# Compact node order, a plain query store, a reordered tile join and feed-forward, and blocks in chunks of 7, 7, 7, 4 in a six-layer graph network

### What does this kernel compute?

```python
h = relu(layernorm(x))
x = x + L0(h)      # GAT, 8 heads; then elu, x + h, layernorm*gamma+beta, relu(ln @ W1 + b1) @ W2 + b2 + h
h = relu(layernorm(x))
x = x + L1(h)      # two transformer_conv, 4 heads, with edge features
h = relu(layernorm(x))
x = x + L2(h)      # dot-product attention, 4 heads, + x @ Wr + br
h = relu(layernorm(x))
x = x + L3(h)      # two GATv2, 8 heads, each followed by relu and layernorm*g+be

def transformer_conv(x, src, dst, edge_attr, Wq, bq, Wk, bk, Wv, bv, We, Wskip, bskip):
    q, k, v, e = x @ Wq + bq, x @ Wk + bk, x @ Wv + bv, edge_attr @ We   # then split in heads
    alpha = einsum('ehc,ehc->eh', q[dst], k[src] + e) / sqrt(C)
    expa = exp(alpha - segment_max(alpha, dst)[dst])
    attn = expa / (segment_sum(expa, dst)[dst] + 1e-16)
    return segment_sum(attn * (v[src] + e), dst) + x @ Wskip + bskip
```

### Which lines change?

- In the first stage each node's row of `er_tab` is widened from 8 to 272 floats: the 8 attention terms, two index columns (`part_i`, `node_id_i`), the features `x` and the normalized input. This row is scattered to compact order once. During the first sweep `x_sb`, `res` and the two columns are loaded back from it, and `src_col` is rewritten with the compact number of each source, which comes with the gathered row. From then on all node tables are in compact order.
- Other stages store `q_rows` with a plain DMA per chunk; the scatters on GpSimd are gone.
- Before the output, `x_sb` is scattered back to node order (12 blocks in the stage before the last, 13 in the last) and loaded again.
- `tiles()` transposes the maxima first, scans straight from PSUM without copies, computes `take` before `keep`, and puts the joining of the maxima and denominators between the large operations.
- In the feed-forward stage gamma and beta are folded into `w1` and `b1`, ScalarE does the normalization, PSUM takes eight outputs, the additions are done four blocks at a time, and the exponentials and roots of the next chunk stand inside the feed-forward of this one.
- Chunks are 7, 7, 7, 4 in all stages that join tiles, but for the one with the feed-forward, where they stay 4, 7, 7, 7, as in the first.

```diff
-        self.er_tab = dram("er_tab", [NP + P, 8])
+        self.er_tab = dram("er_tab", [NP + P, 16 + 2 * D])
+        self.node_tab = dram("node_tab", [NP, D])
...
+                if kind == "gat":
+                    for t, lo, hi in ((order, 8, 10), (pl.x_sb, 16, 16 + D), (pl.res, 16 + D, 16 + 2 * D)):
+                        sp.dma_start(t[:, :, :], pl.er_tab[0:pl.NP, lo:hi].rearrange("(b p) w -> p b w", p=P)
+                                     ).then_inc(order_loaded, 16)
...
+                    nt = tiles_of(n)
+                    v.tensor_copy(pl.src_col[:, i * G:i * G + nt], rows[u][:, 0:nt, D + H + 1])
...
     edges = [0] + [FIRST_CHUNK + -(-(NB - FIRST_CHUNK) * c // (CHUNKS - 1)) for c in range(CHUNKS)]
+    if merge and after != "ffn":
+        edges = [NB - e for e in reversed(edges)]
...
+                    if out is not None:
+                        sp.wait_ge(x_scattered, 16 * NB)
+                        sp.dma_start(pl.x_sb[:, :, :], pl.node_tab.rearrange("(b p) c -> p b c", p=P)).then_inc(x_loaded, 16)
...
+                        if not gat:
+                            sp.dma_start(pl.q_tab[lo * P:hi * P, :].rearrange("(b p) w -> p b w", p=P), q_rows[:, lo:hi, :]
+                                         ).then_inc(stored, 16)
...
+                    for b in range(*leaving):
+                        pool.indirect_dma_start(out=pl.node_tab, out_offset=bass.IndirectOffsetOnAxis(
+                            ap=pl.node_c_i[:, b:b + 1], axis=0), in_=pl.x_sb[:, b, :], in_offset=None
+                            ).then_inc(x_scattered, 16)
...
-                if proj:
+                if proj and gat:
+                    pool.wait_ge(x_copied, 16)
                     for c, (lo, hi) in enumerate(chunks):
-                        if gat:
-                            rows_ready(pool, c)
+                        rows_ready(pool, c)
                         for b in range(lo, hi):
-                            if not gat:
-                                pool.wait_ge(written, (b + 1) * len(groups))
-                            pool.indirect_dma_start(out=q_tab, out_offset=bass.IndirectOffsetOnAxis(
+                            pool.indirect_dma_start(out=pl.er_tab, out_offset=bass.IndirectOffsetOnAxis(
                                 ap=pl.compact_i[:, b:b + 1], axis=0), in_=q_rows[:, b, :], in_offset=None
...
-                    for lo, hi, n_rows, bank in ((0, D, P, 0), (D, D + H, H, 2), (D + H, W, H, 4)):
+                    for lo, hi, n_rows, bank in ((D + H, W, H, 4), (D, D + H, H, 2), (0, D, P, 0)):
...
                 def tiles():
-                    n = 0
-                    for to, n_rows, bank in ((num, P, 0), (den, H, 2), (top, H, 4)):
-                        for half, (a, b) in enumerate(HALVES):
-                            n += 1
-                            act.wait_ge(turned_tiles, n)
-                            act.activation(to[:, a * P:b * P], ps[bank + half][0:n_rows, 0:(b - a) * P], ACT.Copy
-                                           ).then_inc(copied, 1)
-                    act.wait_ge(args_ready, 1)
+                    act.wait_ge(take_ready, 2)
+                    act.activation(take_e[:, :], take[:, :], ACT.Exp, scale=scale).then_inc(exps_ready, 1)
+                    for half, (a, b) in enumerate(HALVES):
+                        act.wait_ge(turned_tiles, 5 + half)
+                        act.activation(num[:, a * P:b * P], ps[half][:, 0:(b - a) * P], ACT.Copy).then_inc(num_copied, 1)
+                    act.wait_ge(keep_ready, 1)
                     act.activation(keep_e[:, :], keep[:, :], ACT.Exp, scale=scale).then_inc(exps_ready, 1)
-                    act.activation(take_e[:, :], take[:, :], ACT.Exp, scale=scale).then_inc(exps_ready, 1)
...
+                def ffn_norm(b):
+                    act.activation(pl.hn[:, b, :], h[:, b, :], ACT.Identity, scale=rstd[:, b:b + 1], bias=shift[:, b:b + 1]
+                                   ).then_inc(ffn_normed, 1)
...
                     for b in range(lo, hi):
+                        if b + 3 < hi:
+                            ffn_norm(b + 3)
                         if b + 1 < hi:
                             ffn_copy(b + 1)
                         ffn_relu(b)
+                        if c + 1 < len(chunks) and b == lo + 1:
+                            elus(c + 1)
+                        if c + 1 < len(chunks) and b == lo + 3:
+                            roots(c + 1)
...
-                    for b in range(lo, hi):
-                        v.wait_ge(ffn_done, b + 1)
-                        v.tensor_tensor(pl.x_sb[:, b, :], pl.x_sb[:, b, :], ffn_ps[b % 2][:, 0:D], ALU.add).then_inc(ffn_added, 1)
-                    v.wait_ge(ffn_added, hi)
+                    v.wait_ge(ffn_done, hi)
+                    for n, b in enumerate(range(lo, hi, 4)):
+                        e = min(b + 4, hi)
+                        ins = v.tensor_tensor(pl.x_sb[:, b:e, :], pl.x_sb[:, b:e, :],
+                                              ffn_ps[n][:, 0:(e - b) * D].rearrange("p (b d) -> p b d", d=D), ALU.add)
```

More of the change, by code:

```diff
@@ L754, in _ @@
                 if kind == "gat":
+                    sp.wait_ge(order_loaded, 48)
                     for u in range(2):
@@ L1173, in node_stage @@
             own = sb("own", [P, NB, W])
+            own_i, own_has = (pl.part_c_i, pl.has_edges_c) if out is None else (pl.part_i, pl.has_edges)
+            x_scattered = sem.lasting("x_scattered")[0]
+            x_loaded = sem("x_loaded")
+            leaving = {"norm": (0, NB // 2), "norm_stream": (NB // 2, NB)}.get(after, (0, 0))
             share, weight = sb("share", [P, NB, H]), sb("weight", [P, NB, H])
@@ L1179, in node_stage @@
             joined_rows = part_tab[pl.TT * P:pl.TT * P + pl.TT, :]
[L1180 to L1183, removed]
+            own_got = [sem.lasting(f"own_gathered{c}_{hi - lo}") for c, (lo, hi) in enumerate(chunks)]
+            turned_tiles, num_copied = sem("turned_tiles"), sem("num_copied")
+            top_run_done, take_ready, keep_ready = sem("top_run_done"), sem("take_ready"), sem("keep_ready")
+            exps_ready, spread = sem("exps_ready"), sem("spread")
+            den_carried, num_carried, back = sem("den_carried"), sem("num_carried"), sem("back")
             firsts_zeroed, firsts_loaded, firsts_joined = sem("firsts_zeroed"), sem("firsts_loaded"), sem("firsts_joined")
@@ L1203, in node_stage @@
         moments_ready, std_ready = sem("moments_ready"), sem("std_ready")
-        rows = [sb(f"row{n}", [P, D]) for n in range(len(vectors))]
+        row_vectors = vectors[2:] if after == "ffn" else vectors
+        rows = [sb(f"row{n}", [P, D]) for n in range(len(row_vectors))]
         vectors_loaded, pieces_loaded = sem("vectors_loaded"), sem("pieces_loaded")
@@ L1251, in _ @@
             def _(sp):
-                for t, a in zip(rows, vectors):
+                for t, a in zip(rows, row_vectors):
                     sp.dma_start(t[:, :], a.partition_broadcast(P)).then_inc(vectors_loaded, 16)
                 if proj:
+                    if gat:
+                        sp.dma_start(q_rows[:, :, 16:16 + D], pl.x_sb[:, :, :]).then_inc(x_copied, 16)
                     for n, wt in enumerate(weights):
@@ L1275, in _ @@
                                  ).then_inc(ffn_loaded, 16)
+                    for t, a in ((gamma_col, vectors[0]), (beta_col, vectors[1])):
+                        sp.dma_start(t[:, :], a.rearrange("(p a) -> p a", a=1), allow_slow_non_contiguous=True
+                                     ).then_inc(ffn_loaded, 16)
                 for t, a in pieces:
@@ L1356, in _ @@
                             ins.then_inc(turned_tiles, 1)
-                    pe.wait_ge(exps_ready, 2)
-                    pe.wait_ge(copied, 6)
-                    for f, bank in ((keep_e, 0), (take_e, 2)):
-                        for half, (a, b) in enumerate(HALVES):
-                            pe.matmul(ps[bank + half][:, 0:(b - a) * P], head[0:H, :], f[:, a * P:b * P], start=True,
-                                      stop=True).then_inc(spread, 1)
-                    pe.wait_ge(carried, 2)
+                    pe.wait_ge(top_run_done, 2)
@@ new lines, in _ @@
+                    for g in range(TB):
+                        ins = pe.transpose(ps[7][:, back_lo + g * H:back_lo + (g + 1) * H], top_run[:, g * P:(g + 1) * P],
+                                           pl.ident[0:H, 0:H])
+                    ins.then_inc(back, 1)
+                    pe.wait_ge(exps_ready, 1)
+                    pe.wait_ge(join_args, 1)
+                    for half, (a, b) in enumerate(HALVES):
+                        pe.matmul(ps[6 + half][:, 0:(b - a) * P], head[0:H, :], take_e[:, a * P:b * P], start=True,
+                                  stop=True).then_inc(spread, 1)
@@ new lines, in _ @@
+                    pe.wait_ge(exps_ready, 2)
+                    for half, (a, b) in enumerate(HALVES):
```

(82 more changed lines are left out.)

122 lines of the change are left out of this document (66 added, 56 removed).

### What does the profiler show before the change?

The page is one execution under the profiler, slowest core; times in us unless marked ns, Lnnn a source line. Parts: engine busy times, 40 slices in busy tenths (PEclk is TensorE's granted clock), DMA queues, the critical chain, the costliest instruction groups (busy, mean ns, idle before and its releaser), DMA issues. The chain is left out here.

```text
span 6898.2 us, 100093 instructions
## 1 busy us (share of the span) xinstructions
PE 4408.9 (64%) x25901; PEld 3951.2 (57%) x25901; DVE 5262.6 (76%) x9430; ACT 3137.2 (45%) x5509; POOL 4812.4 (70%) x5080
## 2 busy tenths in 40 slices
PE   2777776577777557777746666654666663666663
PEld 1677675466666546666625555544555552555553
DVE  5787876488888668888856666656888885888887
ACT  1777775444444224444424344424555542555552
POOL 4777774377777577777747777757777775777774
PEclk6777776789988888889867777767777776777776
DMA  2788886299999679999938888845676663676663
GB/s 75 215 233 232 236 228 188 64 294 297 299 295 294 193 223 297 296 297 296 293 109 244 243 244 244 243 140 165 198 197 198 199 182 102 196 200 198 197 196 105
DMA packets 1275816, 1490.99 MB, mean 216 GB/s; under 512 B 395524, under 2 KB 967587, under 8 KB 1275252
## 3 DMA queue, kind: packets, MB, share of 16 engines
q1 hardware_dynamic: 1075428, 991.23, 46.4%
q0 software_dynamic: 199824, 493.36, 25.7%
HBM read 1065.64 MB, written 418.20 MB: 215 GB/s over the span
## 5 line engine op out<-in xcount | busy, mean ns | idle before, releaser
L766 POOL DMA_INDIRECT s_rows<-kv_tab,src_col x2346 | 2218.0, 945 | 733.9 <-issue 686.8
L911 PE MATMUL bank<-s_msg,s_hot 128*128 128x144 f32 (+1 forms) x9408 | 1808.8, 349 | 304.4 <-ACT s_part L806 290.5
L766 POOL DMA_INDIRECT s_rows<-xl_tab,src_col x1564 | 1475.9, 944 | 489.5 <-issue 460.0
L886 PE MATMUL bank<-s_qwin,s_hot_t 128*128 128x128 f32 (+1 forms) x9408 | 1626.1, 327 | 281.7 <-DVE s_prod L1026 145.8
L911 PEld LDWEIGHTS bank<-s_msg,s_hot 128*128 128x128 f32 x9408 | 1600.4, 244 | 358.2 <-ACT s_part L806 318.9
L886 PEld LDWEIGHTS bank<-s_qwin,s_hot_t 128*128 128x128 f32 x9408 | 1527.4, 247 | 303.8 <-issue 190.8
L806 ACT ACTIVATE s_part<-bank 128x288 f32<-128x288 f32 (+1 forms) x2352 | 919.7, 403 | 859.7 <-PE bank L911 795.7
L800 ACT ACTIVATE s_prob<-s_diff 32x128 f32<-32x128 f32 (+1 forms) x588 | 181.2, 308 | 1839.9 <-DVE s_diff L975 1815.9
L901 PE MATMUL bank<-ident,s_alpha 128*32 128x128 f32 (+1 forms) x588 | 181.2, 308 | 1143.1 <-DVE s_msg L1063 862.9
L766 POOL DMA_INDIRECT s_rows<-gat_tab,src_col x782 | 740.8, 947 | 242.6 <-issue 227.1
L901 PEld LDWEIGHTS bank<-ident,s_alpha 128*32 128x32 f32 (+1 forms) x588 | 63.3, 108 | 1252.1 <-issue 1252.1
(11 more groups left out here) (301 smaller groups left out, 4780.4 us busy)
## 6 DMA issues: line engine op xcount, KB each, us to landing
s_qwin<-q_tab SPq DMA_DIRECT2D x3920, 64.0 KB
part_tab<-s_part SPq DMA_DIRECT2D x294, 576.0 KB
part_tab<-s_part SPq DMA_DIRECT2D x294, 544.0 KB
s_ranks<-rank_tab SPq DMA_DIRECT2D x588, 256.0 KB
s_attr_t<-attr_tab SPq DMA_DIRECT2D x196, 512.0 KB
attr_tab<-s_attr_t SPq DMA_DIRECT2D x98, 512.0 KB, 4.3
s_rows<-kv_tab,src_col POOLq DMA_INDIRECT x2346
s_rows<-xl_tab,src_col POOLq DMA_INDIRECT x1564
```

The costliest lines, as they stand in the source:

```text
L766: pool.indirect_dma_start(out=rows[u][:, t, :], out_offset=None, in_=tab, in_offset=bass.IndirectOffsetOnAxis(ap=pl.src_col[:, i * G + t:i ...
L886: ins = pe.matmul(q_ps[h][:, (t - h * per) * QW:(t - h * per + 1) * QW], hot_t[u % 2][:, t * P:(t + 1) * P], qwin[u][:, t, :], start=True, ...
L911: ins = pe.matmul(part_ps[c % 2][:, t * W:(t + 1) * W], hot[u][:, PAIR * c + t, :], msg[u % 2][:, PAIR * c + t, :], start=True, stop=True)
```

### How fast was the old version?

| what | value |
|---|---|
| time, median of 3 | 6899.29 us (6898.45 to 6904.2) |
| profiled execution, its own time | 6900.15 us |
| its span | 6898.2 us |
| granted TensorE clock, mean | 0.775 |
| busy: PE / DVE / ACT / POOL | 4408.9 / 5262.6 / 3137.2 / 4812.4 us |
| as shares of the span | 64% / 76% / 45% / 70% |
| DMA | 1490.99 MB, mean 216 GB/s |
| stretch 1170 to 1362 us (stage with the feed-forward) | DVE 100.52, ACT 70.62, POOL 50.62 us busy of 192 |
| stretch 2390 to 2500 us (the stage between the two transformer convolutions) | DVE 43.84, ACT 16.30, POOL 69.38 us busy of 110 |
| stretch 6805 to 6898 us (the last stage) | DVE 58.31, ACT 7.69, POOL 26.91 us busy of 93 |

### Did it help?

New time over old: 0.9788, so faster.

The changed kernel takes 6755.19 us (6751.72 to 6762.86), the kernel before 6900.82 us beside it: a ratio of 0.9788 (95% interval 0.9778 to 0.9799), 146 us less. Forecast were 6766 us and 133 us less.

What follows compares the result with a forecast made beforehand. Time was taken to lie in serial waits of the node stages between barely changing sweeps. Queries -56, joins -48, feed-forward -40, costs +8 and +3 sum to -133 us: 6766 us, 8 times in 10 between 6715 and 6820.

Steps and rivals of the forecast that it cites:

- Queries: Projecting stages: plain stores replace 25 GpSimd scatters, giving about 20 us between the transformer convolutions, 12 us in three later; -56 us.
- the flat 12 us: Three later projecting stages: more VectorE work per chunk, so about 12 us gained in each, shorter last chunk included.
- Tile join: Six joins between sweeps: no copies, maxima first, small operations filling waits; 30.5 us to 22.5 us each, -48 us.
- Feed-forward: Feed-forward stage: a chunk's join and normalization overlap its predecessor's feed-forward, three times about 11 us, plus some 7; -40 us.
- the 7 us: Feed-forward stage: some 7 us gained from normalization leaving VectorE, counted beside the overlap.
- The costs: First stage and sweep: wider scatters, extra copies, strided loads, GpSimd-bound slot, +8 us; last stage: reloading x, later first chunk, +3 us.
- The strongest other side: First sweep: pitched 8-float reads or added copy costing over 1.5 us per group eat the gain; about 6915 us; slower 0.03.

### Why was the prediction right?

**The main cause: three serial chains between the sweeps were cut.** The kernel went from 6900.8 to 6755.2 us. Put back one at a time in the changed kernel, the scattered queries cost 63.3 us, the old tile join 63.7 us and the old feed-forward 24.2 us; the compact order that lets the queries be stored plainly costs 11.3 us by itself. 63.3 + 63.7 + 24.2 + 3.8 (the chunk order, not clear of noise) − 11.3 = 144 us, against 146 measured. The single terms were missed by more than the total: with the chunk order the queries gave 11 us more than forecast, the join 16 us more and the feed-forward 16 us less. That the sum came within 13 us is partly luck.

**Queries: forecast 56 us, measured 63.** The step was that GpSimd's 25 scatters behind its 25 gathers hold the end of a stage, by 20 us between the transformer convolutions and 12 us in the three later ones, the shorter last chunk included (the old chunk order by itself cost 3.8 us, not clear of noise). With the scatters back, those four tails returned from 20.6, 30.7, 20.6 and 22.8 us to 38.6, 38.6, 38.5 and 39.8 us: 18.0, 7.9, 17.9 and 17.0 us, and the stage with the feed-forward, which the forecast left out, by 2.3 us. The first gave 18 us and not 20: the forecast had the sweep follow a store that lands 3 us behind VectorE, and it starts 6.4 us behind VectorE's last row. The mis-sized term is the flat 12 us. With the scatters, every tail is about 39 us, 25 scatters and what follows them, whatever VectorE does; without them the tail is VectorE's own. Stages before a GATv2 project two outputs, not four, so their tail is short and they gained nearly as much as the light stage. The normalizing stage with four outputs gained 8. The Trainium skill, "Perfetto Trace Analysis", section "GPSIMD Engine Instruction", advises timing GpSimd by the spacing of starts rather than by shown durations; here the 0.97 us shown for a scatter and its spacing of 1.27 us differ by 0.30 us, and the tail only comes out with the spacing.

**Tile join: forecast 48 us, measured 64.** The step was 30.5 us down to an estimated 22.5 in each of six joins. The trace of the last one shows 19.3 us. Turning the maxima first and scanning them from PSUM started the first scan 1.1 us after the first transpose (6680.48 for 6679.37), where it had waited 4.7 us (6815.64 for 6810.94). In the last stage before the change VectorE was itself busy until 6815.4, with an addition over all of `x` (3.49 us) and the clearing of `first`; both now stand elsewhere. The joining of maxima and denominators fell into waits that VectorE had anyway. Five joins gave 8.7 to 12.1 us. The one between the two GATv2 gave only 7.2 us, because the folding of beta into the weights stands ahead of it on VectorE and TensorE: VectorE waits for the beta column until 5591.10, TensorE's transposes start at 5592.50, 6.3 us behind the last gather of `last_rows` (3.7 us in the last stage), and the first scan at 5594.68. The clearing of `first` is late as well, and VectorE waits another 1.62 us for the first rows. Together that is the 5.2 us by which this join is longer than the last one (31.8 for 26.5). Its rows after the change:

```profile
5591.10 0.28 DVE L1775 COPY s_beta_wide<-s_beta_col 128x128 f32<-128x128 f32 x1 [14.00 <-DMA s_beta_col<-in_L_gnn_be]
...
5593.71 0.90 DVE L1607 MEMSET s_first<- 128x1008 f32 x1 [0.28 <-PE bank L1397]
...
5594.68 1.21 DVE L1614 TENSOR_TENSOR_SCAN s_top_run<-whole_pen,bank 8x512 f32<-8x512 f32 x1
...
5601.91 0.22 DVE L1627 TENSOR_TENSOR s_m_run<-bank,goes_on_pen 128x56 f32<-128x56 f32 x1 [1.62 <-DMA s_first<-part_tab]
```

This is read from the trace; moving the folding or the clearing was not tried.

**Feed-forward: forecast 40 us, measured 24.** The step was that a chunk's normalization and its predecessor's feed-forward overlap, about 11 us three times, and that 7 us more come from normalization leaving VectorE. The overlap is there: a full turn fell from 34.8 us with the old code to 24.5 us. The three turns gave 6.9 us (the first, of a short chunk), 10.3 us and 10.2 us (the third, up to the last addition of the feed-forward): 27.4 us, and the whole tail gave 27.7 us. So the term that failed is the 7 us: beside the turns nothing was gained. VectorE is busy 5.2 us less in a full turn (14.6 us for 19.8), but the normalization went to ScalarE, and the new turn is filled by TensorE (busy 21.2 of 24.5 us) and ScalarE (18.5), while VectorE waits 9.0 us in three places. The kernel's time rose by 24.2 us and not 27.7 when the old code was put back; two later tails of that profile were 1.4 and 2.3 us shorter, so the last 3 us are within what profiles differ by.

Part of each turn's gain came through TensorE's clock, which the forecast did not name. In the old turn TensorE had nothing to do for 9.69 us before the feed-forward and for 3.19 us behind it, and each time it came back at a granted clock of 0.50, the lower level of 1.2 GHz. The rows of the kernel before, with the window over the projection (us, busy of PE, PEld, DVE, ACT and POOL, granted clock, DMA share, GB/s):

```profile
1271.30 0.86 PE L1384 MATMUL bank<-ident,hn 128*128 128x128 f32 x2 [3.19 <-ACT hn L1498]
1272.14 2.07 PE L1394 MATMUL bank<-s_wcat,s_ht 128*128 128x512 f32 x2
...
1274.32 0.29 DVE L1670 TENSOR_TENSOR s_q_rows<-bank,s_bias 128x128 f32<-128x128 f32 x1 [3.03 <-PE bank L1394]
```

```profile
1272.00:1277.00 5.00, 5.00 (x9) 2.06 (x8) 1.64 (x6) 1.89 (x7) 0.99 (x1) 0.50 0.00 1
```

In the changed kernel the projection follows the feed-forward at once; the granted clock is 1.00 (2.4 GHz) in each stretch of 10 us from 1244 to 1314, and the same pair takes 1.12 us:

```profile
1252.01 1.12 PE L1449 MATMUL bank<-s_wcat,s_ht 128*128 128x512 f32 x2 [0.26 <-ACT s_ht L1581]
```

At the upper level the 5.00 us of work would take 2.5 us, an estimate from these rows; the first blocks of the old feed-forward (8 products in 2.07 us in place of 1.06) may hold as much again. By this estimate some 2.5 to 5 us of the 10.3 us of a full turn are the clock's, given back by the overlap that keeps TensorE fed. No run separates the two.

ScalarE's timeline in the changed kernel shows what stands among the hidden-layer activations now:

```profile
1262.11 1.28 ACT L1521 ACT_TABLE_LOAD   x1
1263.40 0.95 ACT L1521 ACTIVATE s_below<-s_below 128x896 f32<-128x896 f32 x1
...
1267.53 1.28 ACT L1516 ACT_TABLE_LOAD   x1
1268.82 0.30 ACT L1516 ACTIVATE s_std<-s_moments,eps 128x7 f32<-128x7 f32 x1
```

Two loads of activation tables, 1.28 us each, and the exponentials sit in the middle of the feed-forward in place of beside it. The Trainium skill, "ScalarE: Activation LUTs", section "What ACT_TABLE_LOAD costs", gives about 1283 ns for a load; the trace agrees. The first turn, of a short chunk, gained less than a full one. The last chunk's feed-forward has nothing left to overlap with: VectorE waits 12.96 us for it.

**The costs: forecast 11 us, measured 11.3, but made up otherwise.** With only the compact order in the kernel, it took 6910.75 us against 6899.45. The step was 8 us in the first stage and first sweep, for wider scatters, added copies, three loads and a slot of extra work, and 3 us in the last stage. What came was 6.7 us before the first sweep, nothing in the sweep and 4.4 us in the last stage. Most of the first stage's share was the order of two DMA issues: the copy of x ahead of the weights made the first sweep start 6.0 us later than with the copy behind them (164.5 for 158.5 us, 157.1 before the change); with the copy behind the weights the kernel took 6746.27 us in all. The sweep itself, forecast to bear a slot of extra work, took 977.2 to 980.2 us in the runs with the change and 978.9 before. In the last stage the addition over all of `x` now waits for the reload of `x`, and so falls among GpSimd's own-row gathers:

```profile
6699.88 0.78 SPq L1329 DMA_DIRECT2D x_sb<-node_tab  x1
...
6708.98 3.49 DVE L1787 TENSOR_TENSOR x_sb<-x_sb,s_row 128x3200 f32<-128x3200 f32 x1 [10.30 <-DMA x_sb<-node_tab]
6709.72 3.57 POOL L1370 DMA_INDIRECT s_own<-part_tab,part_i  x1 [0.30 <-issue]
...
6715.02 0.21 DVE L1673 TENSOR_SCALAR s_share<-s_own 128x56 f32<-128x56 f32 x1 [2.55 <-DMA s_own<-part_tab,part_i]
```

The first chunk of 7 is usable 12.9 us after its first gather, where it was 10.1 us in the stage ahead of the dot-product attention (3441.8 to 3451.87). 2.6 us of the difference is the gather that took 3.57 us in place of 0.94: it was issued under the addition and ended 0.82 us behind it. Before the change this addition ran ahead of the join (6810.74 to 6814.23), while GpSimd had nothing to issue. Putting it elsewhere was not tried.

**The strongest other side**, that reading 8 floats at a pitch of 1,088 bytes, or the added copy, would cost 1.5 us in each of the first sweep's 98 groups, did not come: the sweep did not lengthen beyond 1.3 us in all. GpSimd issues its 8 gathers at 1.25 us each in a group of 10 us, and neither came to stand before it.

### What carries over to other kernels?

Where a stage ends at the same distance behind one engine's chain whatever the other engines do (39 us here in four unlike stages), that chain sets the end; take the work off it, and each stage then falls to its own next limit, which has to be priced stage by stage. Work moved from one engine to another in a loop that the other engine fills (ScalarE 18.5 and TensorE 21.2 of 24.5 us here) is not a second gain beside the overlap. When a data order is changed so that later stages may store plainly, look at what the preparation puts ahead of the first loads: here the position of one copy was half of its cost. And look at what a moved operation lands on: the long addition on VectorE, once harmless, held up a gather in the last stage.

### What was not expected of the hardware?

- An indirect DMA on GpSimd shows the same time for rows of 32 bytes (`er_tab` before, 0.97 us, 1.27 us from start to start), of 512 bytes (`q_tab`) and of 1,088 bytes (`er_tab` after): the width of the row costs nothing on this engine at these sizes.
- A gather issued while VectorE adds over all of `x` (128x3200, both inputs in SBUF, 3.49 us) waits for it. In all seven profiles with the change one gather of the last stage, the sixth or seventh, took 3.13 to 4.27 us in place of 0.94. It started 0.04 to 1.17 us behind the addition's start and ended 0.81 to 0.82 us behind the addition's end, every time. The reload of `x` is not the cause: the addition waits for it, so it had landed. Other gathers of 1.2 to 1.8 us in that stage lie under VectorE's operations of 0.69 and 1.09 us.
- In the tail of the feed-forward stage the granted clock was 0.82 before and 0.98 after (0.84 with the old feed-forward put back), that is, nearer to the upper of the two levels of 1.2 and 2.4 GHz, with TensorE busy 81 of 121.5 us before and 70 of 89.1 us after. The windows of the kernel before and after (us, busy of each engine, granted clock, DMA share, GB/s):

```profile
1241.60:1363.10 121.50, 81.20 (x434) 58.35 (x432) 61.13 (x223) 52.58 (x167) 24.24 (x26) 0.82 0.12 42
```

```profile
1237.40:1326.50 89.10, 69.59 (x414) 49.83 (x413) 44.73 (x174) 55.64 (x175) 0.00 (x0) 0.98 0.19 57
```

Where both kernels ran at the upper level, the spacing of ScalarE's hidden-layer groups was 1.90 us in both (1294.99 to 1296.89 before, 1293.37 to 1295.26 after). The clock's share of the gain lies in the stretches that the kernel before ran at 0.50.
